# GpSimd's product of the next drive waits for the h of the slot that it stands in

## The edit

The product of scan step k + 1 stands in the slot of scan k. It gets one more wait: for VectorE's h of the LSTM step in that slot. The product that opens a chunk and those of the two chunks ahead of the LSTM have no such wait, nor have slots without an LSTM step.

```diff
-    def put_drive(u, k):
+    def put_drive(u, k, step=0):
...
         if n >= 2:
             pool.wait_ge(scan_done, n - 1)
+        if step:
+            pool.wait_ge(h_done, step)
         nc.gpsimd.tensor_tensor(flat(drive[:, n % 2, :, :]), du[:, j, :], rows[:, (u * S + s_) % ROWS, 0, :], ALU.mult).then_inc(driven, 1)
...
+    step_now = {"h": 0}
+
     def mamba_scan_pool(u, early):
...
             if k + 1 < NS:
-                put_drive(u, k + 1)
+                put_drive(u, k + 1, step_now["h"])
...
             next(lstm, None)
+            step_now["h"] = i * CH + slot + 1 if i < NCH and slot < CH else 0
```

## What the kernel has to compute

```
# state-space scan, 256 channels x 16 states, 4 sequences of 1024 steps
def step(h, inp):
    d_t, b_t, c_t, u_t = inp
    dA = jnp.exp(d_t[..., None] * A)
    h = dA * h + d_t[..., None] * b_t[:, None, :] * u_t[..., None]
    y = jnp.einsum('bds,bs->bd', h, c_t)
...
# LSTM, 20 units
def step(carry, xg_t):
    h, c = carry
    g = xg_t + h @ W_hh.T
    i, f, gg, o = jnp.split(g, 4, axis=-1)
    c = jax.nn.sigmoid(f) * c + jax.nn.sigmoid(i) * jnp.tanh(gg)
    h = jax.nn.sigmoid(o) * jnp.tanh(c)
```

## Where the time went without the edit

| | before |
|---|---|
| median of three runs | 3049.94 us (3046.9 to 3051.22) |
| the profiled execution's own time, and its span | 3049.58 us, 3047.8 us |
| busy PE, DVE, ACT, POOL | 2512.8, 1891.7, 1384.6, 1014.8 us |
| chain that ended last | PE 41%, DVE 32%, ACT 12%, issue 8%, POOL 1% |
| the 177 scans from 420 us on | 1215 ns least, 1392 ns median, 2281 ns most |
| period 0, around 327 us | h 326.56 + 0.16, product 327.02 + 1.27, scan 327.35 + 2.02, small add 328.37 + 1.00 |
| layer from 1500 us, a later scan | h 1513.20 + 0.16, scan 1513.39 + 1.40, product 1513.66 + 2.18 |

### Profiler output for the unedited kernel

The page is one execution under the profiler, slowest core; times in us unless marked ns, Lnnn a source line. Parts: engine busy times, 40 slices in busy tenths (PEclk is TensorE's granted clock), DMA queues, the critical chain, the costliest instruction groups (busy, mean ns, idle before and its releaser), DMA issues.

```text
span 3047.8 us, 31113 instructions
## 1 busy us (share of the span) xinstructions
PE 2512.8 (82%) x7376; PEld 1272.4 (42%) x7376; DVE 1891.7 (62%) x6562; ACT 1384.6 (45%) x4624; POOL 1014.8 (33%) x913
## 2 busy tenths in 40 slices
PE   5677864489987999799978999699979996899698
PEld 1223442254444444444434444444444445444444
DVE  5575885467766777577756876677755555444322
ACT  3323333345544554455544554455534444444233
POOL 4343464135432564244523653245520002000200
PEclk8797556579995999689987999699968996898589
DMA  3232331023220332122311321123201210121021
GB/s 121 84 85 72 114 101 39 0 59 100 73 84 16 103 101 67 29 82 80 108 46 44 106 82 60 37 73 111 80 12 65 69 56 11 42 70 56 6 81 59
DMA packets 111776, 204.74 MB, mean 67 GB/s; under 512 B 14799, under 2 KB 24422, under 8 KB 111592
## 3 DMA queue, kind: packets, MB, share of 16 engines
q1 hardware_dynamic: 111592, 202.75, 22.1%
HBM read 195.36 MB, written 7.34 MB: 67 GB/s over the span
## 4 chain that ended last, share of the span: by engine, by line
PE 41%; DVE 32%; ACT 12%; issue 8%; POOL 1%; DVEq 0%; POOLq 0%; ACTq 0%
PE p_hid L651 9%; DVE state L1215 7%; PE p_turn L912 6%; ACT cell_t L926 4%; PE p_misc L668 4%; DVE cell L942 3%; DVE add_c L939 3%; DVE weighed L1224 3%; PE p_acc L668 3%; DVE p_turn L936 2%; DVE terms L828 2%; PE p_gate L465 2%; DVE hist L947 2%; PE p_hid L962 2%; PE p_up L469 1%
## 5 line engine op out<-in xcount | busy, mean ns | idle before, releaser
L912 PEld LDWEIGHTS p_turn<-hist,w_hh 22*128 22x128 f32 x2048 | 366.6, 222 | 1027.6 <-DVE hist L947 887.9
L912 PE MATMUL p_turn<-hist,w_hh 22*128 22x4 f32 x2048 | 452.2, 289 | 344.7 <-DVE hist L947 327.1
L651 PE MATMUL p_hid<-xhat,w 128*128 128x512 f32 x1024 | 580.9, 650 | 8.0 <-DVE xhat L381 7.2
L926 ACT ACTIVATE cell_t<-cell 20x4 f32<-20x4 f32 x1024 | 207.7, 203 | 679.8 <-DVE cell L942 679.8
L1142 POOL TENSOR_TENSOR drive<-du,rows 128x512 f32<-128x512 f32 x256 | 453.9, 1773 | 66.8 <-DVE p_turn L1215 28.5
L712 ACT ACTIVATE hid<-p_hid,b1f 128x512 f32<-128x512 f32 x512 | 351.8, 687 | 262.8 <-PE p_misc L668 141.2
L936 DVE SCALAR_TENSOR_TENSOR p_turn<-p_turn,cell 20x4 f32<-20x4 f32 x1024 | 170.7, 167 | 459.3 <-ACT p_turn L922 435.7
L388 POOL TENSOR_TENSOR n_rstd<-n_var,minus_half 128x4 f32<-128x4 f32 x56 | 61.7, 1103 | 1076.1 <-DVE n_var L376 1076.1
L1161 POOL TENSOR_TENSOR y<-y,weighed 128x512 f32<-128x512 f32 x192 | 242.4, 1263 | 411.1 <-DVE weighed L1224 410.4
L947 DVE SCALAR_TENSOR_TENSOR hist<-p_turn,cell_t 20x4 f32<-20x4 f32 x1024 | 162.6, 159 | 275.6 <-ACT cell_t L926 275.6
L922 ACT ACTIVATE p_turn<-p_turn 96x4 f32<-96x4 f32 x1024 | 157.9, 154 | 374.1 <-PE p_turn L912 371.3
(11 more groups left out here) (220 smaller groups left out, 3404.3 us busy)
## 6 DMA issues: line engine op xcount, KB each, us to landing
rows<-rows_dram SPq DMA_DIRECT2D x128, 512.0 KB, 5.1
w<-w_dram SPq DMA_DIRECT2D x128, 256.0 KB, 2.7
w<-in_w2T SPq DMA_DIRECT2D x128, 256.0 KB, 2.7
comb_b<-comb_dram SPq DMA_DIRECT2D x64, 512.0 KB, 4.6
rows<-comb_dram SPq DMA_DIRECT2D x128, 128.0 KB, 2.9
w<-in_w1T SPq DMA_DIRECT2D x16, 256.0 KB, 2.7
w_dram<-w SPq DMA_DIRECT2D x16, 256.0 KB, 2.1
out_xT<-result SPq DMA_DIRECT2D x8, 256.0 KB, 2.5
```

The lines of the kernel that those rows point to most:

```text
L651: nc.tensor.matmul(p_hid[:, v % 2, :], w1[:, v // FB, (v % FB) * P:(v % FB + 1) * P], xhat[:, :], start=True, stop=True).then_inc(g_h, 1)
L912: nc.tensor.matmul(gate_bank(i)[:, :, t:t + 1], w_hh[:, :], before, start=False, stop=False, skip_group_check=True).then_inc(gates_done, 1)
L926: nc.scalar.activation(cell_t[64:64 + PE_, :], cell[32:32 + PE_, :], ACT.Tanh, scale=0.5).then_inc(cell_tanh, 1)
```

## Forecast, written ahead of the run

The prediction took the LSTM chain, with VectorE's work behind the h, to bound the slot where the change acts. 15 slots x 0.74 us = 11 us, little elsewhere, gave 3039 us, range 3029 to 3048.

## On the chip

About level: a run takes 0.43% less time than it did.

The kernel takes 3037.17 us (median of five runs, 3028.63 to 3042.27) against 3049.94 us before (five runs, 3046.9 to 3051.95). The ratio is 0.9957, with a 95% interval of 0.9937 to 0.9977: 0.43% or 13 us faster. The profiled execution took 3042.27 us with a span of 3040.5 us, 7.3 us shorter than the span before.

What follows compares the result with a forecast made beforehand.

Steps and rivals of the forecast that it cites:

- The main cause, and the main claim: Slots with scan and LSTM: scan and GpSimd's product slow each other, whoever starts first wins; the wait starts L936 0.74 us earlier.
- The sum: 15 slots of 0.74 us, 11 us, to 3039 us: Layers' slow-scan slots: some 15 of 20 layers have one scan of 2.2 us, each gaining 0.74 us, 11 us together.
- The 15: Estimated layers with a 2.2 us scan: a layer's scans average 11.4 us, against 11.6 with one and 10.8 without.
- The 0.74: Gain per slot: L936 then waits for the activation instead of the scan, starting at 1456.56 in place of 1457.30.
- That the longer products cost nothing: GpSimd in such a slot: the product takes 0.96 us more but has two slots to finish, so it costs nothing.
- That the gain stays because TensorE is idle in that slot: Slot of the slow scan: TensorE is idle there, so the gain of 0.74 us should stay.
- That nothing moves elsewhere: Other slots: little moves; period 0 keeps its 2.02 us scans; a layer's first product enters the first scan's slot, under 0.1 us.
- The way to the other side: Layer's first scan: released product reaches memory first, stretching 20 scans by up to 0.98 us, near 3058 us; slower 0.08.

## Review

### Why the prediction was right

- **The main cause, and the main claim.** The claim was that scan and product hold each other up, that whoever starts first keeps its speed, and that the wait puts the product behind the scan. That is what happened: in 13 of 20 layers the third scan went from 2.2 to 1.22 us, the product that used to start 0.15 us ahead of it now starts 0.14 us behind and takes 2.14 in place of 1.26 us. With the wait on that product alone the kernel took 3035.4 us (ratio 0.9948 to the kernel before); with the wait on all products but that one 3047.59 us (0.9996). VectorE's next small operation of the LSTM chain (L936) queues behind the scan and starts about 0.91 us earlier, counted from the scan's start, in all but one of these slots (0.65 us). So the whole gain follows from the reversed order in the slot of a layer's third scan, 13 of which it changes.
- **The sum: 15 slots of 0.74 us, 11 us, to 3039 us.** It was 13 slots of about 0.91 us, 12 us, and the median 3037.17 us. Both factors were off, in opposite directions, so that the sum came this close is partly luck. The 15 came from a mean over all scans. There are 16 slow scans outside period 0, but two are not third ones and stayed at 2.28 us, and one third scan of 1.87 us went to 2.15: ahead of these VectorE stands idle for 0.37 us behind the h, for no wait that the profile shows, and the product starts in that time, with the wait or without it. The 0.74 was mis-sized in its start: L936 was taken to wait for both activations, while it needs only the first (L922), which ends 0.2 us before the second. After the change L936 starts 1.32 us behind the scan's start, and before it 2.23 us: 0.91 us.
- **That the longer products cost nothing.** Right: GpSimd's products took 27.7 us more in all, and not one of the 192 scans waits for its drive; the idle time ahead of them is 6.6 us in both kernels.
- **That the gain stays because TensorE is idle in that slot.** The gain stayed: the stretches of the 20 layers' scans became 11.5 us shorter in all. The reason is only part of it. In each of the 13 slots TensorE had stood idle for 0.67 or 0.68 us ahead of the next LSTM step's matmul, less than the 0.91 us, and after the change it stands idle there for 0.03 us at most: in the slot shown, the time from one LSTM matmul to the next fell by 0.74 us (2.96 to 2.22). The difference is not lost, since in the slot behind it VectorE's larger work sets when L936 starts, 1.57 us after the start of the h both before and after.
- **That nothing moves elsewhere.** Right for the ten scans of 2.02 us in period 0, which are still there, and for each layer's first product, which moved out of the gap into the first scan's slot: that scan takes 1.23 us in place of 1.22. The prediction did not have the gaps between layers: the 15 inside a period came out 3.7 us shorter in the profiled pair, for a reason that stays open.
- **The way to the other side: that the released product gets ahead of a layer's first scan, at up to 0.98 us in each of 20 layers.** It did not happen, since VectorE starts its scan 0.03 us after the h and GpSimd its product 0.17 us after it. The margin is 0.14 us. That the danger was real, the run shows in which the product waits for the LSTM's cell (VectorE's L942), 0.4 us ahead of the h: the 20 first scans took 2.06 us, and the kernel 3064.99 us, 0.54% slower than before.
- **What the prediction did not see.** The prediction took the scans of 1.4 us as they are, and a forecast made later took them for scans with a product behind them. They are scans with the add to y still running at their start: 152 of them kept 1.36 to 1.40 us when the product was held back until the scan had ended. It did not matter for this change, but it made the forecast for that kernel wrong (3052.36 us where 3012 to 3030 were expected).

### What to carry to other kernels

Where the same instruction shows two lengths in the trace (here 1.22 and 2.20 us), look at what the other engine had running at its start, not at what came behind it. A wait can buy time by changing who starts first, when the engine that is made to wait has slack. Here it had to be released just behind the start of the operation that matters: the same wait 0.4 us earlier cost 16 us against the kernel before, and one at the end of that operation pushed the collision onto the next large one and gave the gain back. Before adding such a wait, list the slots in which it can bind and pay; here that was one product in eight, in 13 of 20 layers.

### What the runs showed of the hardware

In these runs the operation that starts second does not share, it all but stops until the first one ends. From the rows of four runs, the time lost by VectorE (its scan takes 1.22 us undisturbed, L841 0.69) against the time for which an earlier GpSimd operation still ran:

| VectorE's operation, what ran | still ran | longer by |
|---|---|---|
| scan of 2.20 us before, product until 1456.18 | 1.11 us | 0.98 us |
| scan of 2.06 us, product released by the cell, until 1461.50 | 0.98 us | 0.84 us |
| L841 of 0.95 us, product released by the scan, until 1015.64 | 0.40 us | 0.26 us |
| scan of 1.40 us after, add to y until 1013.31 | 0.31 us | 0.18 us |

Each time it is the overlap less 0.13 or 0.14 us. The other way round GpSimd's product, 1.26 us alone, loses nearly all of what is left of a scan: started at 1448.20 behind a scan that ends at 1449.28, it took 0.88 us longer for 1.08 us of overlap. Even the small add of 128x4 elements, 0.20 us alone (at 312.68 us in the kernel before), took 1.00 us beside a scan that had started earlier (at 328.37).

The Trainium skill, "SBUF — State Buffer", section "Who interferes with whom", says that VectorE and GpSimd share a port pair as an exclusive lock, that a VectorE instruction with two inputs in SBUF contends with a GpSimd instruction that reads SBUF, and: "Issue order, not op shape, decides who blocks." The rows here agree: both inputs of the scan, of the weighting in a layer and of L841 lie in SBUF, and the first to start keeps its own length. That section of the Trainium skill also says that a VectorE instruction with at most one input in SBUF does not contend with GpSimd, outside the modes that use two ports. The rows agree: in the run whose product waits for the scan's end, L828 of 128x512 elements, one of whose inputs lies in PSUM (matmuls write it there), took its usual 0.75 us at 1010.44 although the product ran until 1010.86. L828 started 80 times in that run while a product or an add to y was running, and took 0.75 us each time. The LSTM's small L939, with one input in PSUM too, took its usual 0.15 us at 1012.02 beside the add to y from 1011.87.
